# A DLRM tower on one core: layers as single fp32 products, longer rings, and turns in three transposes

## The chip, the cores and the metric

The kernel runs on one core of a Trainium2 chip. Its time is the time of one execution on the device in microseconds (us); the median of the runs shown is used. Names used below: PE is the engine of the matrix products (PEld its weight loads), DVE the vector engine, ACT the scalar engine, POOL the GpSimd engine, SP the sync engine, whose queue issues most of the plain transfers.

## The reference, cut to what matters

```python
e = stack([tbl_f[ids[:, f]] for f in range(26)], axis=1)      # 2048 samples x 26 rows of 128 floats
combined = concatenate([dense[:, None, :], e], axis=1)        # 27 features a sample
inter = einsum('bfd,bgd->bfg', combined, combined)            # 27 x 27 products a sample
z = concatenate([dense, inter[:, iu, ju]], axis=1)            # 351 pairs above the diagonal
h = concatenate([z, dense], axis=1)                           # 607 columns
h = relu(h @ W_top1 + b_top1)                                 # 512
h = relu(h @ W_top2 + b_top2)                                 # 256
y = h @ W_top3                                                # 1
```

All of it is in fp32. Eleven of the 26 tables have 1000 rows; the others have 1250, 12500 or 125000.

## The kernel before

The 2048 samples are cut into 16 tiles of 128, four tiles to a block of 512, so there are four blocks. The features of a sample reach the big array `emb` (feature values on the partitions, samples and features along them) in two ways.

- **Looked up.** The eleven tables of 1000 rows are held on the chip in two parts, high and low (`table_hl`), made in the first block by ACT (`high`, L493) and DVE (`low`, L584). For each of these tables and each block (a step `look`, 44 in all) DVE makes eight one-hot matrices of 128 x 512 (`hots`, L596) from the sample numbers (`lids`, one transfer each), and PE multiplies them with the table, twice for each one-hot (L393, L394). The one-hots stand in a ring of `HOTS = 6`, the numbers in a ring of `LIDS = 2`. ACT places the result in `emb` (L499).
- **Gathered.** For the other 15 features and each tile POOL issues one indirect DMA of 128 rows (L370), 60 in a block, 240 in all. They land in `rows`, a ring of `ROW_SLOTS = 5` groups of up to four features; the last group of a tile has three gathered features and the dense one, brought by SP (`drow`). PE transposes a group (`embed`, L404), ACT places it (L509). At the start of each block POOL waits until all grams of the block before are done (`wait(pool, grams_done, t)`, L363).

When a block is complete, PE makes the 27 x 27 products of each tile (`gram`, L424, 64 products of two samples each in a tile), alternately in `mix_ps` and `emb_ps`. DVE transposes each tile's result in 32 x 32 squares (`turn`, four instructions of 32 partitions, L614) into `turned`, of which there are two. Gram t waits for turn t-2. ACT copies the pairs wanted out of `turned` (`pairs`, L518 to L525). Then PE transposes the pairs back (`z`, L436), and the layers follow: `l1` in four parts c = 3 (dense), 0, 1, 2, `l2`, and `l3`.

In `l1` and `l2` each operand is held as a high and a low part of type fp32r, and each product is made of three: high x high, low x high and high x low (L454 to L456, L471 to L473). ACT makes the high part, DVE subtracts it from the value to get the low part: of the weights (`weights`, L571 to L643), of the dense features (L507, L604), of z (L542, L623) and of the first hidden layer (L549, L550, L629). `l3` (L479) is made in plain fp32.

`turned` and `pairs` lie in the memory of the one-hot ring, so the first `hots` of a block waits until z of the block before is done (L592).

The order of the work on each engine is written out: every step gets a nominal time with `at(...)`, all steps are sorted by it, and each engine runs its own steps in that order, waiting on semaphores. A nominal time only orders; it does not delay. POOL alone runs outside of this list. SP's queue holds the table loads, the numbers (`lids`), the dense rows (`drow`) and the weights, in this order of nominal times.

Of the kernel before, what the change touches and what calls it, by code (L numbers as in the profile page):

```python
# [5 lines left out]
BATCH, DIM, TABLES = 2048, 128, 26  # L6
# [3 lines left out]
FEATURES = TABLES + 1  # L10
# [12 lines left out]
BAND = 5  # L23
# [23 lines left out]
def dlrm_tower(nc, dense, ids_gathered, ids_looked_up, tables, w1_dense, w1_pairs, b1, w2, b2, w3, out):  # L47
# [16 lines left out]
    ROW_SLOTS = 5  # L64
# [7 lines left out]
    HOTS = 6  # L72
    LIDS = 2
    EMB_BANKS = 4
    Z_SLOTS = H1_SLOTS = 2
    PAIR_SLOTS = 4
# [50 lines left out]
    for b in range(BLOCKS):  # L127
# [5 lines left out]
        at(last_rows + 4.4, "gram", first + 2)  # L133
        at(last_rows + 4.5, "turn", first + 1)
        at(last_rows + 4.6, "pairs", first)
        at(last_rows + 8.5, "gram", first + 3)
        at(last_rows + 8.6, "turn", first + 2)
        at(last_rows + 8.7, "pairs", first + 1)
        at(last_rows + 12.7, "turn", first + 3)
        at(last_rows + 12.8, "pairs", first + 2)  # L140
        at(last_rows + 16.9, "pairs", first + 3)
        after = ends(b)
        at(after + 0.1, "l1", b, 3)
        for c in range(3):
            at(after + 6.5 + 0.1 * c, "z", b, c)
            at(after + 8.5 + 3.0 * c, "l1", b, c)
        for n in range(N1):
            at(after + (15.0 + 0.7 * n if n < H1_SLOTS else 19.6 + 2.2 * (n - H1_SLOTS)), "h1", b, n)
# [20 lines left out]
    for b in range(1, BLOCKS):  # L169
        t = b * IN_BLOCK  # L170
        assert STEP_NO["l1", b - 1, 3] < STEP_NO["embed", t, len(GROUP[t]) - 1]

    ctx = ExitStack()
    with ctx:
# [12 lines left out]
        room = sb("room", [128, 2 * (H1_SLOTS + Z_SLOTS) * BLOCK])  # L187
        h1h = nc.alloc_sbuf_tensor_at("h1h", [128, H1_SLOTS, BLOCK], fp32r, offset=room_at)
        h1l = nc.alloc_sbuf_tensor_at("h1l", [128, H1_SLOTS, BLOCK], fp32r, offset=room_at + H1_SLOTS * BLOCK * 4)
        z_at = room_at + 2 * H1_SLOTS * BLOCK * 4  # L190
        zh = nc.alloc_sbuf_tensor_at("zh", [128, Z_SLOTS, BLOCK], fp32r, offset=z_at)
        zl = nc.alloc_sbuf_tensor_at("zl", [128, Z_SLOTS, BLOCK], fp32r, offset=z_at + Z_SLOTS * BLOCK * 4)
        h2 = nc.alloc_sbuf_tensor_at("h2", [128, N2, BLOCK], fp32, offset=z_at)
        w1_stage = nc.alloc_sbuf_tensor_at("w1_stage", [128, 5, HIDDEN1], fp32, offset=room_at)
        w2_stage = nc.alloc_sbuf_tensor_at("w2_stage", [128, N1, HIDDEN2], fp32, offset=room_at + 5 * HIDDEN1 * 4)
# [7 lines left out]

        hot_at = nc.sbuf_base
        hot = sb("hot", [128, HOTS, BLOCK], fp32r)
        turned = nc.alloc_sbuf_tensor_at("turned", [128, 2, SIDE, 32], fp32, offset=hot_at)
        pairs = nc.alloc_sbuf_tensor_at("pairs", [128, PAIR_SLOTS, PAIRS], fp32, offset=hot_at + 2 * SIDE * 32 * 4)
        lids = sb("lids", [128, LIDS, BLOCK], i16)
        dense_h = sb("dense_h", [128, BLOCK], fp32r)
        dense_l = sb("dense_l", [128, BLOCK], fp32r)  # L210
        w1h = sb("w1h", [128, 4, HIDDEN1], fp32r)
        w1l = sb("w1l", [128, 4, HIDDEN1], fp32r)
        w2h = sb("w2h", [128, N1, HIDDEN2], fp32r)
# [475 lines left out]
```

## Time and profile before

| | |
|---|---|
| median of 3 runs | 446.96 us (442.75 to 448.31) |
| profiled execution | 446.08 us, span 444.3 us |
| busy, share of the span | PE 82%, PE weight load 67%, DVE 58%, ACT 37%, POOL 60% |
| granted clock of PE, mean | 0.942 of full speed |
| chain that ended last | POOL 42%, PE 28%, issue 14%, DVE 9%, ACT 4%, DMA 3% |
| DMA moved | 30.76 MB, mean 69 GB/s |

The span runs from the first to the last instruction on the profiled core; the execution's own time is 1.8 us longer. A busy share is an average over blocks and stages. PE instructions overlap, so that a sum of their durations is more than their time; the distance from one start to the next says what one costs. The chain is followed back from the last instruction: at each step to what released it. "Issue" is time in which the engine waited for nothing that the profile shows.

### The profile page before, as it was taken

Reading aid. Unit: us, or ns where it says so; the run is one execution under the profiler, and the core shown is the slowest. Engines: PE = TensorE matmul, PEld = TensorE weight load, DVE = VectorE, ACT = ScalarE, POOL = GpSimd, SP = SyncE. Lnnn points to the kernel's source line nnn. Section 1 sums busy time; section 2 is a strip of 40 time slices with the busy share of each in tenths; the row PEclk is TensorE's granted clock in tenths of the full one; section 3 lists DMA queues with packets and bytes.
Section 4 is the critical chain, followed back from the end, with each engine's and each line's share of the span. In section 5 each row is a group of like instructions: output and inputs, shape, how many; then the busy total and the mean of one; then the engine's idle time right before and its main releaser. Section 6 shows DMA issues by size and latency. Waiting matters only on the chain.

```text
span 444.3 us, 8222 instructions
## 1 busy us (share of the span) xinstructions
PE 364.8 (82%) x3404; PEld 298.1 (67%) x3404; DVE 258.5 (58%) x481; ACT 162.2 (37%) x358; POOL 265.1 (60%) x248
## 2 busy tenths in 40 slices
PE   7719977368789999958789999958789999968786
PEld 7517756257668787748668777757668787757663
DVE  3728994408745678606855677607754678508721
ACT  3405653312315544412325534322415544412423
POOL 7878887740577778750477777750477778750000
PEclk9968996969989999969999999969999999969999
DMA  7982121210122222220012223220022223210000
GB/s 245 392 231 72 55 66 56 68 49 3 31 58 73 65 78 66 81 62 4 25 49 77 65 81 81 79 60 3 27 63 68 69 76 78 65 43 3 1 1 0
DMA packets 19873, 30.76 MB, mean 69 GB/s; under 512 B 5657, under 2 KB 13977, under 8 KB 19836
## 3 DMA queue, kind: packets, MB, share of 16 engines
q0 software_dynamic: 7680, 15.74, 12.8%
q1 hardware_dynamic: 12148, 14.48, 10.4%
q8 instruction: 27, 0.44, 0.4%
q14 instruction: 10, 0.08, 0.1%
q10 hardware_dynamic: 8, 0.01, 0.0%
HBM read 30.21 MB, written 0.01 MB: 68 GB/s over the span
## 4 chain that ended last, share of the span: by engine, by line
POOL 42%; PE 28%; issue 14%; DVE 9%; ACT 4%; DMA 3%; POOLq 0%; ACTq 0%
POOL rows L370 42%; DVE turned L614 8%; PE emb_ps L424 5%; PE mix_ps L424 5%; PE emb_ps L393 3%; DMA rows<-table,gather_ids 3%; PE emb_ps L394 3%; PE emb_ps L404 3%; PE mix_ps L454 2%; PE mix_ps L455 2%; PE mix_ps L456 2%; PE mix_ps L471 1%; PE mix_ps L473 1%; PE mix_ps L472 1%; PE emb_ps L436 1%
## 5 line engine op out<-in xcount | busy, mean ns | idle before, releaser
L370 POOL DMA_INDIRECT rows<-table,gather_ids x240 | 264.2, 1101 | 130.2 <-issue 70.7
L596 DVE TENSOR_SCALAR hot<-lids,row_number 128x512 fp32r<-128x512 int16 x352 | 152.0, 491 | 41.5 <-PE emb_ps L394 23.1
L393 PE MATMUL emb_ps<-hot,table_hl 128*128 128x512 f32 x352 | 145.2, 413 | 21.2 <-DVE hot L596 21.0
L394 PE MATMUL emb_ps<-hot,table_hl 128*128 128x512 f32 x352 | 139.7, 397 | 0.0
L393 PEld LDWEIGHTS emb_ps<-hot,table_hl 128*128 128x128 f32 x352 | 67.5, 192 | 43.2 <-issue 14.2
L499 ACT ACTIVATE emb<-emb_ps 128x512 f32<-128x512 f32 x44 | 50.6, 1151 | 85.4 <-PE emb_ps L394 85.4
L394 PEld LDWEIGHTS emb_ps<-hot,table_hl 128*128 128x128 f32 x352 | 67.6, 192 | 12.1
L509 ACT ACTIVATE emb<-emb_ps 128x512 f32<-128x512 f32 x64 | 44.4, 694 | 70.3 <-PE emb_ps L404 70.2
L404 PE MATMUL emb_ps<-ident,rows 128*128 128x128 f32 x256 | 42.8, 294 | 30.4 <-DMA rows<-table,gather_ids 30.4
L404 PEld LDWEIGHTS emb_ps<-ident,rows 128*128 128x128 f32 x256 | 33.2, 151 | 40.4 <-DMA rows<-table,gather_ids 34.1
L604 DVE TENSOR_TENSOR dense_l<-emb_ps,dense_h 128x128 fp32r<-128x128 f32 x16 | 6.2, 389 | 73.5 <-ACT emb L509 73.1
L424 PEld LDWEIGHTS mix_ps<-emb 128*64 128x64 f32 x1024 | 37.0, 160 | 2.2 <-issue 2.1
L424 PE MATMUL mix_ps<-emb 128*64 128x52 f32 x1024 | 38.0, 243 | 0.4
L424 PE MATMUL emb_ps<-emb 128*64 128x52 f32 x1024 | 31.7, 221 | 7.2 <-DVE dense_l L604 5.9
L424 PEld LDWEIGHTS emb_ps<-emb 128*64 128x64 f32 x1024 | 30.8, 138 | 8.5 <-ACT emb L509 6.8
L614 DVE STREAM_TRANSPOSE turned<-emb_ps 32x832 uint32<-32x832 uint32 x32 | 33.5, 1046 | 0.8
L614 DVE STREAM_TRANSPOSE turned<-mix_ps 32x832 uint32<-32x832 uint32 x32 | 33.4, 1042 | 0.5
L518 ACT ACTIVATE pairs<-turned 128x110 f32<-128x110 f32 (+4 forms) x80 | 13.3, 242 | 53.1 <-DVE turned L614 53.1
L629 DVE TENSOR_TENSOR h1l<-mix_ps,h1h 128x512 fp32r<-128x512 f32 x16 | 11.0, 690 | 27.6 <-ACT mix_ps L550 27.6
L623 DVE TENSOR_TENSOR zl<-emb_ps,zh 128x512 fp32r<-128x512 f32 (+1 forms) x12 | 7.9, 686 | 25.0 <-ACT zh L542 25.0
L454 PE MATMUL mix_ps<-zh,w1h 128*128 128x512 f32 (+1 forms) x48 | 20.0, 416 | 0.7 <-DVE zl L623 0.5
L455 PE MATMUL mix_ps<-zh,w1l 128*128 128x512 f32 (+1 forms) x48 | 19.2, 400 | 0.0
(49 smaller groups left out, 257.8 us busy)
## 6 DMA issues: line engine op xcount, KB each, us to landing
lids<-ids_looked_up SPq DMA_DIRECT2D x44, 128.0 KB, 3.0
raw<-table SPq DMA_DIRECT2D x11, 512.0 KB, 10.7
rows<-table,gather_ids POOLq DMA_INDIRECT x240, 2.5
rows<-dense SPq DMA_DIRECT2D x16, 64.0 KB, 2.0
w_stage<-w_pairs SPq DMA_DIRECT2D x2, 256.0 KB
w_stage<-w_dense SPq DMA_DIRECT2D x2, 256.0 KB
w_stage<-w SPq DMA_DIRECT2D x1, 512.0 KB
w_stage<-w_pairs SPq DMA_DIRECT2D x1, 190.0 KB
```

What stands on the lines that cost most here:

```text
L370: pool.indirect_dma_start(out=rows[:, use % ROW_SLOTS, q, :], out_offset=None, in_=tables[GATHERED[g]], in_offset=bass.IndirectOffsetOnAxi ...
L393: pe.matmul(bank[:, :], table_hl[:, i, 0, cols], hot[:, n % HOTS, :], start=(c == 0), stop=False)
L394: pe.matmul(bank[:, :], table_hl[:, i, 1, cols], hot[:, n % HOTS, :], start=False, stop=(c == CHUNKS - 1)).then_inc(hot_used, 1)
L404: last = pe.transpose(emb_bank(use)[:, 128 * q:128 * q + 128], rows[:, n % ROW_SLOTS, q, :], ident[:, :])
L424: last = pe.matmul(gram_ps[t % 2][64 * g:64 * g + 64, col:col + 2 * SIDE], emb[:, at_pair + 1:at_pair + 65], bass.AP(emb, at_pair, [[EMB_W ...
L454: pe.matmul(layer_bank(n), w1h[0:k, c, cols], high, start=(c == 3), stop=False)
L455: pe.matmul(layer_bank(n), w1l[0:k, c, cols], high, start=False, stop=False)
L499: act.activation(bass.AP(emb, i, [[EMB_WIDE, 128], [PAIR_WIDE, BLOCK // 2], [SECOND, 2]]), bank.rearrange("p (u e) -> p u e", e=2), ACT.Co ...
L509: act.activation(bass.AP(emb, at_pair + first, [[EMB_WIDE, 128], [PAIR_WIDE, 64], [SECOND, 2], [1, n]]), bank[:, 0:128 * n].rearrange("p ( ...
L518: act.activation(pairs[:, pair_slot, col:col + BAND * wide].rearrange("p (r s) -> p r s", r=BAND), turned[:, slot, r0:r0 + BAND, r0 + BAND ...
L596: dve.tensor_scalar(hot[:, n % HOTS, :], lids[:, k % LIDS, :], row_number[:, c:c + 1], None, ALU.is_equal).then_inc(hot_ready, 1)
L614: last = dve.transpose(turned[part, t % 2, :, :].rearrange("p r (h q) -> p r h q", h=GRAM_BANKS).bitcast(u32), grams[:, SIDE * (j % 2):SID ...
```

## The change

- `l1` and `l2` become one fp32 product each instead of three fp32r ones. All high and low parts of weights, dense features, z and hidden layer go, and with them the copies of ACT and the subtractions of DVE. The weights are loaded straight into `w1_sb` and `w2_sb`; one addition of DVE is left. The dense part of `l1` reads its columns in `emb`, 59 elements apart, instead of a copy.
- Before ACT overwrites the dense features in `emb`, it waits for the dense part of `l1` of the block before (`dense_used`).
- `turned` and `pairs` get memory of their own, shared with z and the hidden layers. The one-hot ring grows from 6 to 10, the ring of numbers from 2 to 3, the ring of row groups from 5 to 8. The first `hots` of a block no longer waits for z.
- A turn has three transposes: all 128 partitions for the left half, then two of 32 partitions for the right half, written over the first's result, after a wait of DVE for its own first one (`all_turned`).
- The nominal times of `hots`, `look`, `gram`, `turn`, `pairs`, `z`, `l1`, `h1`, `l2`, `h2` and `l3` are new.

```diff
-    ROW_SLOTS = 5
+    ROW_SLOTS = 8
-    HOTS = 6
-    LIDS = 2
+    HOTS = 10
+    LIDS = 3
-        return begins(b) + 9.6 + 5.6 * (i + h / 2)
+        return begins(b) + 4.8 + 5.8 * (i + h / 2)
-        if k and LOOKS[k][1] == 0:
-            at(begins(LOOKS[k][0]) + 7.0, "hots", k, 0)
-        else:
-            at(look_time(k - 1, 1) + 0.02 if k else -6.5, "hots", k, 0)
+        at(max(look_time(k - 1, 1) + 0.02, begins(LOOKS[k][0]) + 4.0) if k else -6.5, "hots", k, 0)
...
-            at(after + 6.5 + 0.1 * c, "z", b, c)
-            at(after + 8.5 + 3.0 * c, "l1", b, c)
+            at(after + 5.0 + 0.1 * c, "z", b, c)
+            at(after + 6.5 + 4.0 * c, "l1", b, c)
...
-            at(after + 19.5 + 2.2 * n, "l2", b, n)
-        at(after + 27.5, "h2", b)
-        at(after + 28.5, "l3", b)
-    for j in range(6):
-        at(58 + 2 * j, "weights", j)
+            at(after + 16.0 + 1.0 * n, "h1", b, n)
+            at(after + 18.6 + 1.8 * n, "l2", b, n)
+        at(after + 25.5, "h2", b)
+        at(after + 27.0, "l3", b)
+    at(58, "weights")
...
+        dense_part = bass.AP(emb, FEATURES - 1, [[EMB_WIDE, 128], [32 * PAIR_WIDE, BLOCK // 64], [SECOND, 2], [PAIR_WIDE, 32]])
...
             def l1(b, c):
...
-                    pe.matmul(layer_bank(n), w1h[0:k, c, cols], high, start=(c == 3), stop=False)
-                    pe.matmul(layer_bank(n), w1l[0:k, c, cols], high, start=False, stop=False)
-                    last = pe.matmul(layer_bank(n), w1h[0:k, c, cols], low, start=False, stop=(c == 2))
+                    last = pe.matmul(layer_bank(n), w1_sb[0:KCH[c], c, 128 * n:128 * n + 128], x,
+                                     start=(c == 3), stop=(c == 2))
...
             def l2(b, n):
+                pe.wait_ge(h1_ready, N1 * b + max(n + 1, N2))
                 for m in range(N2):
-                    cols = slice(128 * m, 128 * m + 128)
-                    pe.matmul(layer_bank(m), w2h[:, n, cols], h1h[:, slot, :], start=(n == 0), stop=False)
-                    pe.matmul(layer_bank(m), w2l[:, n, cols], h1h[:, slot, :], start=False, stop=False)
-                    last = pe.matmul(layer_bank(m), w2h[:, n, cols], h1l[:, slot, :], start=False, stop=(n == N1 - 1))
+                    last = pe.matmul(layer_bank(m), w2_sb[:, n, 128 * m:128 * m + 128], h1_x[:, n, :],
+                                     start=(n == 0), stop=(n == N1 - 1))
...
                 if e == len(GROUP[t]) - 1:
-                    act.activation(by_turn(dense_part(dense_h, t)), by_number(bank[:, 128 * n - 128:128 * n]), ACT.Copy)
+                    wait(act, dense_used, t // IN_BLOCK)
...
             def turn(t):
                 dve.wait_ge(grams_done, t + 1)
                 wait(dve, pairs_done, t - 1)
-                for j in range(4):
-                    part = slice(32 * j, 32 * j + 32)
+                for part, right in ((slice(0, 128), 0), (slice(32, 64), 1), (slice(96, 128), 1)):
                     banks = gram_ps[t % 2][part, :].rearrange("p (h x) -> p h x", h=GRAM_BANKS)
                     grams = banks[:, :, 0:2 * SIDE * IN_BANK].rearrange("p h (q r) -> p r h q", r=2 * SIDE)
                     last = dve.transpose(
                         turned[part, t % 2, :, :].rearrange("p r (h q) -> p r h q", h=GRAM_BANKS).bitcast(u32),
-                        grams[:, SIDE * (j % 2):SIDE * (j % 2) + SIDE].bitcast(u32))
+                        grams[:, SIDE * right:SIDE * right + SIDE].bitcast(u32))
+                    if not right:
+                        last.then_inc(all_turned, 1)
+                        dve.wait_ge(all_turned, t + 1)
                 last.then_inc(turn_done, 1)
```

POOL's code, with its wait at each block, is the same in both. So are the tables' parts and the products of the looks.

## Rows read from the trace of the kernel before

**Rows 1.** Groups of instructions: shapes xcount, busy us, mean ns, idle before, releaser

```profile
L370 POOL DMA_INDIRECT rows<-table,gather_ids x240 | 264.2, 1101 | 130.2 <-issue 70.7 <-PE emb_ps L424 57.3 <-PE emb_ps L404 1.2
L499 ACT ACTIVATE emb<-emb_ps 128x512 f32<-128x512 f32 x44 | 50.6, 1151 | 85.4 <-PE emb_ps L394 85.4
...
L542 ACT ACTIVATE zh<-emb_ps 128x512 fp32r<-128x512 f32 (+1 forms) x12 | 6.7, 595 | 17.8 <-PE mix_ps L456 14.9 <-PE emb_ps L436 3.0
```

**Rows 2.** Waits, POOL for PE: us in total, times, longest

```profile
POOL rows L370 <- PE emb_ps L424: 57.3, 3, 19.4
...
POOL rows L370 <- PE emb_ps L404: 1.2, 4, 0.3
```

**Rows 3.** Windows, the gathers of each block: from:to, length, POOL busy (count)

```profile
2.60:95.90 93.30, 75.28 (x60) 0.86 0.46 145
114.50:197.00 82.50, 64.43 (x60) 0.96 0.25 68
216.20:296.20 80.00, 61.91 (x60) 0.97 0.25 70
315.50:396.10 80.60, 62.55 (x60) 0.97 0.24 66
```

**Rows 4.** Timeline, PE between blocks 0 and 1: start, length, line, [idle before, releaser]

```profile
94.72 5.20 PE L424 MATMUL mix_ps<-emb 128*64 128x52 f32 x128
99.84 0.66 PE L404 MATMUL emb_ps<-ident,rows 128*128 128x128 f32 x4
101.98 3.94 PE L424 MATMUL emb_ps<-emb 128*64 128x52 f32 x128 [1.48 <-DVE dense_l L604]
106.02 3.94 PE L424 MATMUL mix_ps<-emb 128*64 128x52 f32 x128
110.33 3.94 PE L424 MATMUL emb_ps<-emb 128*64 128x52 f32 x128 [0.36 <-DVE turned L614]
```

**Rows 5.** Timeline, ACT, DVE and POOL in the same stretch

```profile
100.72 0.70 ACT L509 ACTIVATE emb<-emb_ps 128x512 f32<-128x512 f32 x1
...
105.96 4.22 DVE L614 STREAM_TRANSPOSE turned<-emb_ps 32x832 uint32<-32x832 uint32 x4
...
114.54 0.94 POOL L370 DMA_INDIRECT rows<-table,gather_ids  x1 [18.65 <-PE emb_ps L424]
```

**Rows 6.** Timeline, the last block's layers on PE and its weight loads

```profile
420.34 1.53 PE L436 MATMUL emb_ps<-ident,pairs 128*128 128x128 f32 x12 [2.57 <-ACT pairs L525]
...
423.90 0.39 PE L454 MATMUL mix_ps<-zh,w1h 128*128 128x512 f32 x1
...
430.50 0.39 PE L456 MATMUL mix_ps<-zl,w1h 95*128 95x512 f32 x1
...
440.22 1.88 PE L479 MATMUL mix_ps<-h,w_sb 128*1 128x512 f32 x4 [1.35 <-ACT h L555]
440.65 0.08 PEld L479 LDWEIGHTS mix_ps<-h,w_sb 128*1 128x1 f32 x1 [0.35 <-issue]
```

**Rows 7.** Timeline, where PE stands idle in block 2

```profile
228.83 0.47 PE L393 MATMUL emb_ps<-hot,table_hl 128*128 128x512 f32 x1 [1.95 <-DVE hot L596]
...
293.94 1.12 PE L404 MATMUL emb_ps<-ident,rows 128*128 128x128 f32 x4 [4.26 <-DMA rows<-table,gather_ids]
```

**Rows 8.** Timeline of block 1, runs of one-hots on DVE and gathers under them

```profile
127.79 4.04 DVE L596 TENSOR_SCALAR hot<-lids,row_number 128x512 fp32r<-128x512 int16 x10
128.27 1.30 POOL L370 DMA_INDIRECT rows<-table,gather_ids  x1 [0.30 <-issue]
...
168.40 7.32 DVE L596 TENSOR_SCALAR hot<-lids,row_number 128x512 fp32r<-128x512 int16 x18
170.54 4.05 POOL L370 DMA_INDIRECT rows<-table,gather_ids  x1 [0.30 <-issue]
```

**Rows 9.** Timeline of block 0, DVE and POOL

```profile
30.87 1.70 DVE L596 TENSOR_SCALAR hot<-lids,row_number 128x512 fp32r<-128x512 int16 x4 [11.90 <-DMA lids<-ids_looked_up]
61.43 4.00 POOL L370 DMA_INDIRECT rows<-table,gather_ids  x1 [0.30 <-issue]
```

More of the change, by code:

```diff
@@ L132, in dlrm_tower @@
         at(last_rows + 0.5, "gram", first + 1)
[L133 to L141, printed above, removed]
+        at(last_rows + 4.1, "gram", first + 2)
+        at(last_rows + 4.2, "turn", first + 1)
+        at(last_rows + 4.3, "pairs", first)
+        at(last_rows + 7.7, "gram", first + 3)
+        at(last_rows + 7.8, "turn", first + 2)
+        at(last_rows + 7.9, "pairs", first + 1)
+        at(last_rows + 11.3, "turn", first + 3)
+        at(last_rows + 11.4, "pairs", first + 2)
+        at(last_rows + 14.6, "pairs", first + 3)
         after = ends(b)
@@ L186, in dlrm_tower @@
         room_at = nc.sbuf_base
[L187 to L195, printed above, removed]
+        room = sb("room", [128, 2 * SIDE * 32 + N1 * BLOCK])
+        turned = nc.alloc_sbuf_tensor_at("turned", [128, 2, SIDE, 32], fp32, offset=room_at)
+        z_x = nc.alloc_sbuf_tensor_at("z_x", [128, 3, BLOCK], fp32, offset=room_at)
+        h2 = nc.alloc_sbuf_tensor_at("h2", [128, N2, BLOCK], fp32, offset=room_at)
+        h1_at = room_at + 2 * SIDE * 32 * 4
+        pairs = nc.alloc_sbuf_tensor_at("pairs", [128, IN_BLOCK, PAIRS], fp32, offset=h1_at)
+        h1_x = nc.alloc_sbuf_tensor_at("h1_x", [128, N1, BLOCK], fp32, offset=h1_at)
+        w1_stage = nc.alloc_sbuf_tensor_at("w1_stage", [128, HIDDEN1], fp32, offset=h1_at)
         table_at = nc.sbuf_base
@@ L242, in dlrm_tower @@
         z_full = sem("z_full")
-        l1_done, h1_full = sem("l1_done"), sem("h1_full")
+        dense_used, h1_full = sem("dense_used"), sem("h1_full")
         l2_done = sem("l2_done")
@@ L441, in l1 @@
                 if c == 3:
[L442 removed]
+                    x = dense_part
                     if b == 0:
[L444 removed]
+                        pe.wait_ge(weights_in, 16 * 9)
+                        pe.wait_ge(w1_sum, 1)
                     pe.wait_ge(turn_done, b * IN_BLOCK + 3)
[L446 removed]
                 else:
[L448 removed]
@@ L564, in l3 @@
                 act.dma_start(out[b * BLOCK:(b + 1) * BLOCK, :].rearrange("s o -> o s"), y_rows[:, :]).then_inc(y_out, 16)
-            def weights(j):
-                act.wait_ge(weights_in, 16 * 9)
-                if j == 3:
-                    act.wait_ge(w1_sum, 1)
-                if j < 4:
-                    act.activation(w1h[:, j, :], w1_stage[:, j, :], ACT.Copy).then_inc(w_high, 1)
-                else:
-                    half = slice(2 * (j - 4), 2 * (j - 4) + 2)
-                    act.activation(w2h[:, half, :], w2_stage[:, half, :], ACT.Copy).then_inc(w_high, 1)
             run({"high": high, "look_out": look_out, "embed": embed, "pairs": pair_copies, "z": z,
-                 "h1": h1, "h2": h2_out, "l3": l3, "weights": weights})
+                 "h1": h1, "h2": h2_out, "l3": l3})
             act.wait_ge(y_out, 16 * BLOCKS)
@@ L652, in _ @@
             dve.wait_ge(const_ready, 2)
-            run({"low": low, "hots": hots, "embed": embed, "turn": turn, "z": z, "h1": h1, "weights": weights})
+            run({"low": low, "hots": hots, "turn": turn, "weights": weights})
 def kernel(**inputs):
```

142 lines of the change are left out of this document (34 added, 108 removed).

## The prediction

> **What bounds the kernel now.** I read the chain of waits first: POOL's gathers are its largest part, though POOL is busy only 60% of the span. The groups of instructions say why: 240 gathers of 1.10 us with some 0.3 us of issue behind each, 264.2 + 70.7 us, and nearly all the rest of POOL's idle time, 57.3 us, is three waits for the last gram of a block [rows 1, 2]. The full ring of rows held POOL for only 1.2 us in all [rows 2]. So a block lasts as long as its 60 gathers plus one pause: in block 1 82.5 us of gathers [rows 3] and then about 19 us. The windows of the gathers show that their pace is not constant. Sixty undisturbed gathers would take 60 x (0.94 + 0.31) = 75 us; blocks 1 to 3 need 82.5, 80.0 and 80.6 and block 0 needs 93.3 [rows 3]: 7.5, 5, 5.6 and 18.3 us are lost.
>
> The timeline between two blocks shows the pause [rows 4, 5]. PE runs gram 0 (5.20 us), the transposes of the last group, waits 1.48 us until ACT has placed that group and DVE has made the low part of the dense features, then runs grams 1 and 2. Gram 3 waits 0.36 us for turn 1, which DVE starts when gram 1 ends and which takes 4.22 us. Gram 3's end lets POOL go on (at 114.54).
>
> PE is close behind. In block 2 it has only three idle stretches of weight: about 2.6 us before z, as in the last block [rows 6], 1.95 us before the first look, and 4.26 us for rows just before gram 0 [rows 7]. The last one is the margin by which PE is not the bound.
>
> **The layers.** An fp32r product of 512 columns costs (430.50 - 423.90) / 29 = 0.228 us from start to start (29 steps between these two starts), three cost 0.68. `l3` is plain fp32: two instructions for each product, 440.65 - 440.22 = 0.43 us apart, so 0.86 us for a product [rows 6]. That row has a stationary operand of one column; the new ones have 128. I take 0.86, since a load of 128 columns fits in 0.228 us today; bounds 0.86 and 1.0. So the change makes PE's part longer, not shorter: 16 products in `l1` and 8 in `l2`, 24 x (0.86 - 0.68) = 4.2 us a block. In blocks 0 to 2 this is off the path as long as the margin lasts. The new order helps: the first look and its one-hots no longer wait for z, and stand in the bubble before z, so most of the 2.6 + 1.95 us of early idle time is filled. Margin after: 4.26 + about 4 - 4.2, again about 4 us. PE does come late in the first 40 us of a block, when looks, `l1` and `l2` are interleaved; five slots of rows would then fill (POOL needs about 5.3 us a group), eight (42 us) do not. So the longer ring of rows gains nothing by itself; it keeps the cover.
>
> **The pause.** Without the dense low part gram 1 starts when ACT's placing ends: 100.72 + 0.70 = 101.42, without even the 0.39 us copy that today delays it. It starts at about 101.3 instead of 101.98: 0.65 us earlier [rows 4, 5]. Turn 1 starts with gram 1's end and has three transposes of 1.05 us and a wait for itself. The trace shows no transpose of 128 partitions; every other operation on DVE costs by its columns, so I take 1.05 (bounds 1.05 and 2 x 1.05). The self-wait is a semaphore hop; I take 0.1 (bounds 0 and 0.3). A turn is then 3.25 us instead of 4.22, less than gram 2's 3.94, and gram 3 follows gram 2 without its 0.36 us. Gram 3 ends 0.65 + 0.4 = 1.05 us earlier, and PE alone now sets it. Three pauses: **-3.2 us**.
>
> **The tail.** In the last block z starts when turn 3 and its pair copies are done: 1.05 + 0.97 = 2.0 us earlier. From z to `l3` it takes 440.22 - 420.34 = 19.9 us today [rows 6]; after: 1.5 of z, 12 x 0.86 = 10.3, 8 x 0.86 = 6.9, one relu of about 0.7 and hops, 19.5 to 19.6. Of ACT's two last relus the first now runs beside the last product. Twelve products of c = 0, 1, 2 and eight of `l2` are 3.5 us dearer and the waits for low parts that go are 3.8 us. Tail: **-2.3 us**.
>
> **The pace of the gathers.** Under a run of one-hots DVE starts one every 0.407 us (7.32 us for 18), and gathers take 1.3 us instead of 0.94; once in block 1 one took 4.05 us, to within 0.1 us of the end of an unbroken stretch [rows 8]. In block 0 it happened at 61.43 too, for 4.00 us [rows 9]. With PE in step DVE waits between one-hots and loses little for POOL. The run of 18 came from DVE catching up: before it DVE had waited over 2 us for ACT to make the dense low part, a wait that goes. I take the 4.05 us gather back to 1.3: -2.7. Against it, the ring of 10 starts empty in each block, while POOL has just restarted: 10 one-hots and 4 that the first look consumes, 14 x 0.407 = 5.7 us unbroken instead of 4.04 [rows 8], one gather more at +0.34, +1.0 in three blocks. Sum: **-1.7 us**, bounds +9 and -8 (below).
>
> The Trainium skill, page "SBUF — State Buffer", section "SBUF: two separate sides", says that GpSimd cannot write its descriptors while a vector operation in a two-port mode holds the shared port pair, and that the one that starts first has the pair for the whole instruction. By that rule every one-hot can delay a gather by itself, and longer runs are a danger, not a help; the trace agrees in the 4.05 us, but most gathers under a run get through with 0.34 us.
>
> **Block 0.** DVE's 11.90 us wait for the third list of numbers shrinks, as three lists are now loaded at the start: DVE comes one look (8 x 0.407 us and a low part) further ahead, so its long saturated stretch ends earlier. The same work is spread otherwise; I take 0 (bounds -6, if the 4 us gathers vanish, and +4). The weight parts that ACT and DVE no longer make at 58 to 70 us save nothing on the path: POOL waits for neither. The SP queue has one wait fewer (for the zeroed stage) and issues the same transfers; `lids` and `drow` are issued earlier, since their rings are longer. ACT's new wait for `dense_used` stands some 20 us after the product that it waits for; queued behind it are placings only, cost 0. ACT's first pair copies wait for the addition of the weights near 58, cost 0 at 106.
>
> **Sum.** Against the profiled execution: 446.08 - 3.2 - 2.3 - 1.7 = 438.9 us. That execution lies 0.9 us under the median of the runs, which scatter by 5.6 us; I forecast **439.0 us**, with 435 to 443 as this case's own range (chance 0.57).
>
> **Rivals.**
> *More comes from the pace* (0.18). If DVE, freed of low parts, is seldom in a long run, block 0 loses the excess of gathers such as that at 61.43 (two of them, 2.7 us each) and PE, arriving with less idle time before gram 0, runs it at full clock, 3.94 instead of 5.20 us [rows 4]. For it: the rows at 61.43 and 170.54. Against: the granted clock is low in gram 0 since PE idles 4.26 us before it, and that margin stays by my count. Time: 439 - 5.4 - about 1 = 433.
>
> *The fill of the long ring starves POOL* (0.08), the case on the other side. Place: the first 6 us after turn 3 of each block. If one gather there lasts to the run's end, as at 170.54, it takes up to 5.7 us instead of 1.3 and the 1.0 counted above: about +3.5 us in each of three blocks, 439 + 10.5 = 449.5, slower than the 446.96 before. It decides from an average delay of 2.7 us in a block. Against: the run of 10 at 127.79 cost its gathers only 0.3 us each.
>
> *The dense operand is slow and PE becomes the bound* (0.08). It is read 59 elements apart. ACT takes 1151 ns to write 512 columns so spread and 595 to write them packed [rows 1]. If PE slows by the same 1.93, the four products of c = 3 take 6.7 us instead of 3.4; with the 4.2 us that is 7.5 us more against 4.26 of late idle time. If the early idle time isn't filled, each of three blocks grows by 3.2 us, and the tail by 2, since c = 3 then ends after z could start: 439 + 9.7 + 2 = 451. Against: an fp32 product takes four times as long as its 512 columns at full clock, so the reads are slow already, and with filled bubbles only the tail's 2 us remain.
>
> The Trainium skill, page "Advanced Engine Details and Errata", section "SBUF Cachelines", says that accesses which go to another 16-byte line each time pay a penalty and that two hits on a line are needed to hide it. By it the dense part of `l1` is slower than the others; no row before shows PE with such an operand.
>
> *The change doesn't do what it says* (0.04): the 128-partition transpose costs 2.1 us or more, a turn is again 4.3 us; 0.4 of the pause and 1 of the tail go, 441.5. The remaining 0.05 is spread on both sides.
>
> **How the numbers follow.** Predicted 439.0. Range 431.5 to 447: it takes in the forecast's own range, the rival of 433 with scatter and half of the slower ones. What a measurement here can tell from no change is about 2%: faster begins at 438.0. Of the forecast case some 0.35 lies below that (0.20), the 433 case nearly all (0.17), the rest 0.03: faster 0.40. Slower means over 455.9; the two slow rivals reach that only with their upper ends, 0.07. Same 0.53.
>
> **What would show it.** Right: fp32 products 0.86 us from start to start, transposes of about 1.05 us at 128 partitions, gram 3 starting directly behind gram 2, POOL's waits at blocks near 17.6 us instead of about 19, gathers of blocks 1 to 3 between 79 and 81 us, z to `l3` 19.5 us. Wrong: POOL waiting for the transposes of PE (L404) for microseconds, PE without its idle time before gram 0, a pair of c = 3 instructions over 0.9 us, or gathers of 4 us and more behind each turn 3.

## The result and the profile after

The changed kernel has a median of 429.4 us in ten runs (427.66 to 433.78), the kernel before 446.92 us in ten (442.75 to 449.02). The ratio is 0.9638, with an interval of 0.9595 to 0.968. I had forecast 439.0 us with a range of 431.5 to 447, so the gain is about twice what I expected and the time lies below the range. Timed twice more, both times on one chip, the same kernel had 0.9724 (0.9659 to 0.9789) and 0.9699 (0.965 to 0.9748). A ratio compares the means of undisturbed executions, so it is not quite the quotient of the two medians.

The page of the changed kernel, busy us by engine:

```profile
span 430.4 us, 7915 instructions
PE 381.6 (89%) x3308; PEld 275.5 (64%) x3308; DVE 224.0 (52%) x414; ACT 145.5 (34%) x320; POOL 260.9 (61%) x248
PEclk9986979859999999999999999999999999999999
PE 53%; POOL 32%; issue 9%; DMA 3%; ACT 2%; POOLq 0%
```

PE is busier than before, though 14 us of span are gone, and the chain of waits has turned from POOL (42%) to PE (53%). The mean granted clock is 1.00 of full speed from the end of the first gram 0 (99.51 us) to the last instruction. In the kernel before it was 0.64 to 0.73 over each gram 0; PE had stood idle for 3.66 to 4.26 us shortly ahead of each.

The gathers of each block (from:to, length, POOL busy, count; then PE's granted clock, DMA share, GB/s) answer to [rows 3]:

```profile
2.80:95.40 92.60, 74.56 (x60) 0.84 0.48 148
112.60:192.10 79.50, 61.44 (x60) 1.00 0.27 70
208.10:287.50 79.40, 61.35 (x60) 1.00 0.26 70
303.70:384.30 80.60, 62.60 (x60) 1.00 0.23 63
```

Block 1 gathers 3 us faster than before, block 2 half a us, block 3 not at all. The timeline of PE at the end of block 1 (start, length, line, idle before and its releaser), which answers to [rows 4] and [rows 7]:

```profile
190.08 0.66 PE L374 MATMUL emb_ps<-ident,rows 128*128 128x128 f32 x4 [1.07 <-DMA rows<-table,gather_ids]
190.66 3.94 PE L393 MATMUL mix_ps<-emb 128*64 128x52 f32 x128
194.54 0.66 PE L374 MATMUL emb_ps<-ident,rows 128*128 128x128 f32 x4
196.04 3.94 PE L393 MATMUL emb_ps<-emb 128*64 128x52 f32 x128 [0.85 <-ACT emb L469]
199.79 3.93 PE L393 MATMUL mix_ps<-emb 128*64 128x52 f32 x128
```

The same place in the kernel before:

```profile
194.75 1.12 PE L404 MATMUL emb_ps<-ident,rows 128*128 128x128 f32 x4 [3.66 <-DMA rows<-table,gather_ids]
195.79 5.79 PE L424 MATMUL mix_ps<-emb 128*64 128x52 f32 x128
```

And two windows, 3.9 us of gram 0 before and gram 0 after (from:to, length, busy PE, PE loads, DVE, ACT, POOL, then the granted clock: 0.50 is the level of 1.2 GHz, 1.00 that of 2.4 GHz):

```profile
195.79:199.69 3.90, 3.90 (x75) 3.90 (x74) 0.00 (x0) 0.67 (x1) 0.94 (x1) 0.50 0.19 55
190.66:194.60 3.94, 3.94 (x130) 3.88 (x130) 0.00 (x0) 0.67 (x1) 1.08 (x2) 1.00 0.13 37
```

Gram 0 takes 3.94 us. Before, the same 128 instructions took 5.79 us in this block. PE idles 1.07 us ahead of them, not 3.66 us, and the low clock does not come. Gram 1 waits 0.85 us, not 1.48, and now for ACT's placing alone.

PE has a new wait in the middle of blocks 1 to 3, 2.2 us each time, for the last relu of the layers, which ACT makes behind the placing of a look:

```profile
156.91 1.88 PE L439 MATMUL mix_ps<-h,w_sb 128*1 128x512 f32 x4 [2.22 <-ACT h L508]
```

From these two traces the 13.9 us of span are made up so, each from the starts and ends of grams and gathers: grams 0 of the four blocks 22.0 to 17.1 us, -4.9; the gap between grams 0 and 1, 2.07 us four times, to 1.43, 1.44, 1.94 and 1.44, -2.0; grams 1 to 3 from their first start to their last end, 12.29 to 12.49 us, now 11.41 to 11.84, -2.9; from POOL's start in a block to gram 0, -0.7, -3.2, -0.8 and -0.4, -5.1; the tail behind the last gram 3, 29.8 to 30.6, +0.8. The sum is -14.1; the rest is at the start. These are one execution of each kernel.

The last block's tail, which answers to [rows 6]:

```profile
399.74 7.29 PE L420 MATMUL mix_ps<-emb,w_sb 128*128 128x512 f32 x8
406.84 1.49 PE L405 MATMUL emb_ps<-ident,pairs 128*128 128x128 f32 x12
408.17 10.54 PE L420 MATMUL mix_ps<-z_x,w_sb 128*128 128x512 f32 x24
418.56 7.03 PE L431 MATMUL mix_ps<-h_x,w_sb 128*128 128x512 f32 x16
426.36 1.88 PE L439 MATMUL mix_ps<-h,w_sb 128*1 128x512 f32 x4 [0.78 <-ACT h L508]
```

The dense part of `l1`, eight instructions, takes 7.29 us; the 24 of the other parts take 10.54, 0.43 each. The dense part takes 2.1 times as long for each instruction, and z has to wait for it.

### The profile page after: what moved, and what is told of

Its sections match the earlier page's. It is cut to its first block, busy times and chain, and to the rows that moved or that the text cites. A ratio compares the mean times of both kernels' runs of the same rounds, so it can differ in the third digit from the quotient of the medians.

```text
span 430.4 us, 7915 instructions
## 1 busy us (share of the span) xinstructions
PE 381.6 (89%) x3308; PEld 275.5 (64%) x3308; DVE 224.0 (52%) x414; ACT 145.5 (34%) x320; POOL 260.9 (61%) x248
## 4 chain that ended last, share of the span: by engine, by line
PE 53%; POOL 32%; issue 9%; DMA 3%; ACT 2%; POOLq 0%
POOL rows L340 32%; PE mix_ps L420 12%; PE emb_ps L363 8%; PE emb_ps L364 8%; PE emb_ps L393 7%; PE mix_ps L393 6%; PE mix_ps L431 5%; PE emb_ps L374 4%; DMA rows<-table,gather_ids 3%; PE mix_ps L439 1%; PE emb_ps L405 1%; ACT h L508 1%; ACT emb L469 1%; DMA gather_ids<-ids_gathered 0%; POOLq L168 0%
## 5 line engine op out<-in xcount | busy, mean ns | idle before, releaser
L536 DVE TENSOR_SCALAR hot<-lids,row_number 128x512 fp32r<-128x512 int16 x352 | 159.8, 504 | 93.9 <-PE emb_ps L364 84.0
L363 PE MATMUL emb_ps<-hot,table_hl 128*128 128x512 f32 x352 | 154.1, 438 | 6.7 <-DVE hot L536 6.7
L364 PE MATMUL emb_ps<-hot,table_hl 128*128 128x512 f32 x352 | 140.2, 398 | 0.0
L546 DVE STREAM_TRANSPOSE turned<-mix_ps 32x832 uint32<-32x832 uint32 (+1 forms) x24 | 25.2, 1049 | 62.8 <-PE mix_ps L393 62.4
L420 PE MATMUL mix_ps<-z_x,w_sb 128*128 128x512 f32 (+1 forms) x96 | 43.2, 595 | 0.0
L393 PE MATMUL mix_ps<-emb 128*64 128x52 f32 x1024 | 32.9, 226 | 0.0
L546 DVE STREAM_TRANSPOSE turned<-emb_ps 32x832 uint32<-32x832 uint32 (+1 forms) x24 | 25.2, 1050 | 12.6 <-PE emb_ps L393 12.2
L420 PEld LDWEIGHTS mix_ps<-z_x,w_sb 128*128 128x128 f32 (+1 forms) x96 | 17.6, 190 | 18.6 <-issue 18.2
L431 PE MATMUL mix_ps<-h_x,w_sb 128*128 128x512 f32 x64 | 29.4, 592 | 0.0
L420 PE MATMUL mix_ps<-emb,w_sb 128*128 128x512 f32 x32 | 29.1, 1066 | 0.0
L431 PEld LDWEIGHTS mix_ps<-h_x,w_sb 128*128 128x128 f32 x64 | 11.7, 190 | 10.5 <-issue 10.1
```

The source lines that it names most:

```text
L363: pe.matmul(bank[:, :], table_hl[:, i, 0, cols], hot[:, n % HOTS, :], start=(c == 0), stop=False)
L364: pe.matmul(bank[:, :], table_hl[:, i, 1, cols], hot[:, n % HOTS, :], start=False, stop=(c == CHUNKS - 1)).then_inc(hot_used, 1)
L393: last = pe.matmul(gram_ps[t % 2][64 * g:64 * g + 64, col:col + 2 * SIDE], emb[:, at_pair + 1:at_pair + 65], bass.AP(emb, at_pair, [[EMB_W ...
L420: last = pe.matmul(layer_bank(n), w1_sb[0:KCH[c], c, 128 * n:128 * n + 128], x, start=(c == 3), stop=(c == 2))
L431: last = pe.matmul(layer_bank(m), w2_sb[:, n, 128 * m:128 * m + 128], h1_x[:, n, :], start=(n == 0), stop=(n == N1 - 1))
L536: dve.tensor_scalar(hot[:, n % HOTS, :], lids[:, k % LIDS, :], row_number[:, c:c + 1], None, ALU.is_equal).then_inc(hot_ready, 1)
```

## The experiments

Three theories stand behind the expectations. **Clock theory:** what I had not forecast is gram 0 at full clock, because the new PE work fills the idle time ahead of it. **Ring and order theory:** the longer rings or the new order make the blocks shorter by themselves. **Layers theory:** the end of the low parts is the gain itself. Experiments 1 to 4 ran on one chip, 5 to 8 on a second, 9 to 12 on a third and 13 to 15 on the second again, each group beside the kernel before; across groups ratios to it are compared, and single traces for the pieces.

**1. b_fill.** In the kernel before, products for nothing ahead of the last group but one:

```diff
                 use, n = ("embed", t, e), GROUP_NO[t, e]
+                if t % IN_BLOCK == IN_BLOCK - 1 and e == len(GROUP[t]) - 2:
+                    for _ in range(FILL):      # 16
+                        pe.matmul(mix_ps[:, 0:128], ident[:, :], ident[:, :], start=True, stop=True)
```

> The kernel before, with 16 products of 128 columns that PE makes for nothing, just ahead of the last group but one of each block (the place of its 4 us wait for rows). Clock theory (the gain that I had not forecast is gram 0 running at the full clock, as PE no longer stands idle ahead of it): the four grams 0 take 3.94 us instead of 5.20, 5.79, 5.70 and 5.32, their starts stay, 6 us less in all, 441. Ring theory (the gain comes from the longer rings and the order, and the length of gram 0 only goes with them): gram 0 may get shorter, but the time stays within 1 us of 446.9.

Measured: ratio 0.992 (0.988 to 0.9959), 439.32 us against 443.93. All four grams 0 take 3.94 us in the trace. PE at the end of block 1:

```profile
190.64 0.66 PE L408 MATMUL emb_ps<-ident,rows 128*128 128x128 f32 x4
191.22 3.94 PE L428 MATMUL mix_ps<-emb 128*64 128x52 f32 x128
195.09 0.66 PE L408 MATMUL emb_ps<-ident,rows 128*128 128x128 f32 x4
197.23 3.94 PE L428 MATMUL emb_ps<-emb 128*64 128x52 f32 x128 [1.48 <-DVE dense_l L608]
```

Useless work alone makes the kernel faster, so the idle time ahead of gram 0 is what costs the clock. The gain is 3.5 us by the ratio, not 6. The trace, which is of the fastest of the ten runs, has a second thing: the gathers of block 1 take 79.9 us, not 82.4, with all low parts still made, and from POOL's start to gram 0 the four blocks together are 4.9 us shorter than in the trace before. That is as much as the 5.1 us of the changed kernel, so the faster gathers there are no proof that the missing low parts made them so.

**2. a_packed.** The dense features copied by ACT out of `emb` into a packed array, and `HOTS = 9` for the room:

```diff
+                if e == len(GROUP[t]) - 1:
+                    act.wait_ge(emb_placed, placed["embed", t, e])
+                    c0 = t % IN_BLOCK * TILE
+                    act.activation(dense_x[:, c0:c0 + TILE].rearrange("p (g e q) -> p g e q", g=2, e=2),
+                                   bass.AP(emb, at_pair + FEATURES - 1,
+                                           [[EMB_WIDE, 128], [32 * PAIR_WIDE, 2], [SECOND, 2], [PAIR_WIDE, 32]]),
+                                   ACT.Copy).then_inc(dense_ready, 1)
...
-                    x = dense_part
+                    x = dense_x[:, :]
+                    pe.wait_ge(dense_ready, (b + 1) * IN_BLOCK)
```

> The changed kernel, but ACT copies the dense features from emb into a packed array after placing them, and the dense part of l1 reads that (one-hot ring 9 instead of 10 for the room). Stride theory: the eight instructions of the dense part take 3.45 us instead of 7.28, as those of the other parts. Clock theory for the time: PE is 3.8 us earlier in each block, stands idle some 5 us ahead of gram 0 again, and gram 0 of blocks 1 to 3 goes back to 5.2 to 5.8 us, +4.9; the tail wins 2.4 us, since z need not wait for the dense part; sum 432. Rival (the clock is high for another reason): gram 0 stays at 3.94, 427.

Measured: ratio 0.9639 (0.9583 to 0.9695), 426.94 us. PE in block 2 and at the start of the last tail:

```profile
282.14 1.09 PE L376 MATMUL emb_ps<-ident,rows 128*128 128x128 f32 x4 [3.44 <-DMA rows<-table,gather_ids]
283.16 5.04 PE L395 MATMUL mix_ps<-emb 128*64 128x52 f32 x128
...
395.89 3.70 PE L423 MATMUL mix_ps<-dense_x,w_sb 128*128 128x512 f32 x8
400.63 1.53 PE L407 MATMUL emb_ps<-ident,pairs 128*128 128x128 f32 x12 [1.03 <-ACT pairs L498]
```

The stride costs 3.6 us a block: 3.70 against 7.29. Yet the ratio is that of the changed kernel, and the time is the 427 us of the rival, not 432. PE, now earlier, idles 3.44 us in block 2 and its gram 0 is back at 5.04 us. In blocks 1 and 3 it idled 2.09 and 2.19 us and gram 0 stayed at 3.94, where I had expected the low clock in all three. The idle time was 2.1 to 3.4 us, not the 5 that I had counted; the tail is 28.3 us instead of 30.6.

**3. a_rows5.** `ROW_SLOTS = 5` in the changed kernel.

> The changed kernel with 5 slots of row groups instead of 8. Cover theory (8 slots only keep PE's lateness from reaching POOL): in the trace of the changed kernel POOL starts a group up to 1.7 us before the group five back is transposed, in blocks 1 and 2, less in 3; so POOL waits 1.7, 1.6 and 0.5 us for L374 and the kernel is 2 to 4 us slower, 431.5 to 433.5. Ring theory (rows ahead are what made blocks 1 to 3 shorter): 5 us and more, 435 or above.

Measured: ratio 0.9844 (0.9796 to 0.9892), 437.22 us: some 9 us slower than by the changed kernel's first ratio. That is over the cover theory's range and in the ring theory's (435 or above). POOL's waits (total, times, longest), and for comparison that of the changed kernel:

```profile
POOL rows L340 <- PE emb_ps L374: 7.8, 6, 2.3
```

```profile
POOL rows L340 <- PE emb_ps L374: 1.2, 4, 0.3
```

POOL stands for nearly 2 us more once in each of blocks 1 to 3, 6 us in all. The rows come later by that, PE idles 3.31 and 2.92 us ahead of the grams 0 of blocks 1 and 2, and both fall to 5.49 us, 3.1 more in all. So the trace shows the cover theory's mechanism, with the clock behind it that the theory left out; the number alone would have spoken for its rival. The trace does not have all of the 9 us: its span is 6.5 us longer than the changed kernel's. A trace of one kernel gives the stall of another only by its margins: I had read 1.7 us and it was 2.0 in all three.

**4. a_old_order.** The nominal times of the kernel before in the changed one.

> The changed kernel with the nominal times of the kernel before for hots, look, gram, turn, pairs, z, l1, h1, l2, h2 and l3. Order theory (the new order fills the idle stretches of 2.6 and 1.95 us after each turn 3, and without it PE is too late for the rows): PE needs 4.5 us more ahead of gram 0 where it has 1 to 2 us of idle time, so blocks 1 to 3 grow by 2.5 to 3.5 us each, about 438. Rival (the order is of no weight, the freed memory alone lets DVE run ahead): within 1 us of 429.4.

Measured: ratio 0.9759 (0.9712 to 0.9807), 433.18 us. The time lies between the two expectations, and the reason that I gave is wrong. PE is not too late for the rows; it idles more ahead of gram 0, not less. PE at the end of block 1:

```profile
190.37 0.66 PE L374 MATMUL emb_ps<-ident,rows 128*128 128x128 f32 x4 [3.00 <-DMA rows<-table,gather_ids]
190.95 5.49 PE L393 MATMUL mix_ps<-emb 128*64 128x52 f32 x128
```

All four grams 0 of that trace are slow (6.36, 5.49, 5.49, 5.05). What the new order does is to move idle time: in this trace PE idles 3.00, 2.88 and 2.95 us ahead of the grams 0 of blocks 1 to 3 and not at all for the relu (L508) there. In the changed kernel it idles 2.2 us for that relu in the middle of the block and 1.07, 1.11 and 2.00 us ahead of gram 0. The totals are close, 3.0 against 3.3 us in block 1; the place differs, and with it gram 0.

**5. after_again.**

> The changed kernel itself, so that the others of this call stand beside it on one chip. Ratio to the kernel before 0.96 to 0.97, as in its first timing (0.9638). In the trace, gram 0 of blocks 1 to 3 at 3.94 us wherever PE idles under 2.7 us ahead of it.

Measured: 0.9724 (0.9659 to 0.9789), 432.35 against 445.83 us, just over the ratio expected. Grams 0 of blocks 1 to 3 take 3.94 us, behind 2.46, 0.65 and no idle time.

**6. a_turn4.** Four transposes of 32 partitions in the changed kernel.

> The changed kernel with the four transposes of 32 partitions of the kernel before. Theory of my forecast (turn 1 late for gram 3): gram 3 waits 0.36 to 0.4 us again in each of four blocks, +1.6 us; in the tail z waits for the dense part of l1, which ends 7.3 us after gram 3 where the turn and pairs need 4.2 + 1.4, so nothing is lost there: 429.4 + 1.6 = 431 on the first chip, ratio to the changed kernel 1.004. Rival (a turn's length counts in full in pause and tail): +2.6 and more, 1.006 or above.

Measured: 0.983 (0.9755 to 0.9904), 1.1% over the changed kernel beside it, where the rival had 0.6% or more; the two intervals overlap. The profiled execution, at 442.4 us, was the slowest of its four, so only lengths inside a block are read: grams 1 to 3 take 12.29 us in three blocks, where they take 11.41 with three transposes. I had counted 0.4 us for this; it is 0.88: gram 3 waits 0.67 us for turn 1, and without a wait PE starts it about 0.2 us before the end of the last. That would be 3.5 us in four blocks. The rest of the 1.1% is not traced to a place.

**7. a_rings6_2.** One-hot ring 6, number ring 2, row ring 8.

> The changed kernel with one-hot ring 6 and number ring 2, row ring 8 kept. Theory (one-hots are never what blocks 1 to 3 wait for, DVE is ahead with 6 too): only block 0 differs, where DVE waits for the third list of numbers until 31 us; POOL sets the end of block 0 in both cases: within 1.5 us of the changed kernel. Rival (the one-hot ring carries a part of the gain): PE waits for L536 after each l1 and l2 part, gram 0 some us later in each block, 4 us and more slower.

Measured: 0.9783 (0.9715 to 0.9851), 3.5 us over the changed kernel beside it; the intervals overlap. In its trace block 0 gathers in 93.2 us, two of the grams 0 take 5.49, and gathers of blocks 1 and 2 take 81.1 and 81.4 us. PE does not stand waiting for one-hots, so the rival's mechanism is not there. The two slow grams 0, behind 2.29 and 2.72 us of idle time, are 3.1 us; why the rows come later in this trace stays open.

**8. a_layers_only.** The layers alone: rings 5, 6, 2, four transposes, old nominal times. One more part of the change stays: `turned` and `pairs` have memory of their own, so the first `hots` of a block does not wait for z.

> The changed layers alone: rings 5, 6 and 2, four transposes and the nominal times of the kernel before. Theory (single fp32 products and the strided dense operand cost PE 8 us a block, the rings and the order make the gain): POOL is held by the ring of 5 about 2 us or more in each block, grams 0 run at the low clock, gram 3 waits for turn 1; the sum of the parts measured alone, +9.2 of the row ring, +5.4 of the order, +1.6 of the turns, gives 428 + 16 = 444, near the kernel before (ratio 0.99 to 1.01). Rival (taking the low parts away is the gain itself): ratio under 0.975.

Measured: 0.985 (0.9773 to 0.9927), 437.45 us, against 0.9724 of the whole change beside it. The ratio lies between the theory's 0.99 and the rival's 0.975: some 1.5 of the 2.8% come without the rings, the order and the turns. The parts do not add up: 444 was expected. The ring of 5 does not hold POOL (0.3 us in all), where it held POOL 7.8 us in experiment 3. Between these two the order differs, and the one-hot and number rings and the turns as well; that it is the new order that needs the ring of 8 is my reading and not shown. In the profiled execution, 432.03 us, PE in block 1:

```profile
189.26 0.65 PE L374 MATMUL emb_ps<-ident,rows 128*128 128x128 f32 x4 [2.75 <-DMA rows<-table,gather_ids]
189.84 3.94 PE L393 MATMUL mix_ps<-emb 128*64 128x52 f32 x128
```

In this execution the layers, with that memory, bring gram 0 of blocks 1 to 3 to 3.94 us, and its span, 430.2 us, is that of the changed kernel's trace. It is the fastest of the four. Two others, at 439.06 and 439.78 us, show a mean granted clock of 0.945 and 0.949 where the profiled one has 0.964: behind idle stretches of 2.5 to 2.8 us, as here, gram 0 is probably not at full clock in every execution.

**9. b_turn3.** The kernel before with three transposes alone.

> The kernel before with turns in three transposes, nothing else. By my forecast's terms: a turn is 3.25 us instead of 4.22 (1.05 each and 0.1 for the wait for itself), gram 3 no longer waits 0.36 us (four blocks, 1.5 us), z of the last block starts 1 us earlier on top: 2.5 us less, ratio 0.994. Rival (a transpose of 128 partitions costs more than one of 32): ratio 1.00 or above, and 2 us for the first of a turn.

Measured: 0.9967 (0.9926 to 1.0009); it can't be told from no change, and the interval also holds the 0.994 expected. The groups of instructions by form (busy, mean ns) show what a transpose costs:

```profile
L613 DVE STREAM_TRANSPOSE turned<-emb_ps 32x832 uint32<-32x832 uint32 x16 | 16.8, 1049 | 0.4
L613 DVE STREAM_TRANSPOSE turned<-emb_ps 128x832 uint32<-128x832 uint32 x8 | 8.4, 1049 | 6.6 <-PE emb_ps L424 6.6
```

128 partitions cost what 32 do. Grams 1 to 3 take 11.41 us in all blocks. What that brings is partly eaten in this trace by two gathers of 4.2 and 4.1 us under the first run of one-hots of blocks 1 and 3.

**10. a_packed_fill.** Experiments 1 and 2 together on the changed kernel, with 8 products in blocks 1 to 3.

> The changed kernel with the packed dense features, and 8 products of 128 columns for nothing (16 in block 0) ahead of the last group but one of each block. Clock theory: gram 0 is 3.94 us in all four blocks whatever PE's margin is, where the packed kernel had 5.11 and 5.04 in blocks 0 and 2; 1 to 3 us less than it, ratio 0.957 to 0.962. Rival (the filling makes PE late for the rows by what it takes, 1.7 us a block): ratio 0.966 or above.

Measured: 0.9677 (0.9613 to 0.9742), in the rival's range and over the clock theory's. Gram 0 of block 0 went to 3.94 us, but in block 2 the filling stood behind 1.67 us and before 2.24 us of idle time, and gram 0 took 5.49. A fixed filling in a place with a varying gap is no cure.

**11. a_free_pool.** Without POOL's wait for the grams of the block before:

```diff
-                if t % IN_BLOCK == 0:
-
-                    wait(pool, grams_done, t)
```

> The changed kernel without POOL's wait for the last gram of the block before; the ring of 8 alone holds POOL. POOL theory (the pause of 17 us in POOL's work is what a block's length comes from, as my forecast had it): rows are always there, blocks 1 to 3 shrink to what PE needs, and that is well under 95 us: 10 us less or more. PE theory (in the changed kernel PE has only 1 to 2 us of idle time a block, with the strided dense part in it): blocks 1 to 3 shrink by 2 us each, 423 to 426, ratio 0.95 to 0.96.

Measured: 0.963 (0.9541 to 0.9718), 428.73 us. With the pause of 17 us gone, little or nothing is won against the changed kernel's three ratios (0.9638 to 0.9724); it did not run beside this one. The ring holds POOL now; its waits:

```profile
POOL rows L337 <- PE emb_ps L371: 42.1, 12, 6.3
```

Blocks 2 and 3, from gram 3 to gram 3, take 93.7 and 95.4 us in its trace, where the changed kernel takes 95.6 and 96.4. By these traces PE is the bound of the changed kernel to within 2 us a block; all that it still idles in blocks 2 and 3 here is the 2.2 us for the relu.

**12. a_packed_free_pool.** Both.

> Packed dense features and no POOL wait at the blocks. PE theory: with PE the bound, the 3.8 us of the packed dense part now count in full in each block, on top of 2 us for the pause: about 90 us a block, 412 to 416, ratio 0.925 to 0.935. Rival (something else holds the blocks, as gathers starved by the one-hots, which now run through the grams too): not under 0.95.

Measured: 0.9354 (0.9267 to 0.9441), 417.92 us against 445.18: the fastest kernel of this study, a little over the range expected. The window from the last gram 3 but one to the last (from:to, length, busy PE, PE loads, DVE, ACT, POOL, clock, DMA):

```profile
297.50:389.90 92.40, 89.07 (x819) 65.68 (x817) 53.27 (x100) 34.76 (x83) 40.03 (x40) 0.98 0.16 43
```

Now the time of PE counts for the most part: the packed operand, worth nothing in experiment 2, saves PE 3.6 us a block, and blocks 1 to 3, from gram 3 to gram 3, take 90.7, 92.3 and 92.3 us in place of 93.8, 93.7 and 95.4, and the tail 2.4 us less. I had expected 90. PE still idles 2.2 us in each block for the relu; neither kernel ran without that wait.

**13 to 15.** What was still open was whether the slow dense operand helps or costs, both kernels on one chip.

> The changed kernel once more, as the measure for the packed one beside it: ratio 0.96 to 0.972.

Measured: 0.9699 (0.965 to 0.9748), 430.93 us.

> The packed dense features once more, now on the same chip as the changed kernel. Clock theory: PE idles some 2 to 3.5 us ahead of gram 0 instead of 0.7 to 2.5, so one or two of the four grams 0 fall to 5 us and more, which takes back 1 to 3 of the 2.4 to 3 us that the tail wins: 0 to 2 us faster than the changed kernel. Rival (the strided operand costs in every block): 8 us and more faster.

Measured: 0.9712 (0.9632 to 0.9791), 434.31 us. Its runs spread from 428.58 us upward, those of the changed kernel from 429.53 to 432.01. The rival's 8 us are not there; nor is a gain. In the profiled execution, the slowest at 436.86 us, PE idles 3.33, 3.73 and 4.28 us ahead of the grams 0 of blocks 1 to 3, and all four grams 0 take 5.49 to 5.95 us. In the trace of the same kernel in experiment 2, at 426.05 us, two of four were at 3.94; 4.5 of the 11 us between the two executions are grams 0, most of the rest is the pace of the gathers.

a_layers_packed is experiment 8 with the packed operand of experiment 2.

> The layers alone (rings 5, 6 and 2, four transposes, old nominal times) with packed dense features: PE has 3.8 us more idle time a block than with the strided ones. Clock theory: it idles 4 us and more ahead of gram 0 in every block, so all grams 0 take 5 us and more, as in the kernel before; what is left of the gain is the pause (0.65 us a block), the gathers' pace in block 1 and a tail that is a few us shorter: ratio 0.98 to 0.99. Rival (the gain of the layers has nothing to do with idle time): ratio under 0.975, grams 0 of blocks 1 to 3 at 3.94.

Measured: 0.9874 (0.9806 to 0.9941), 438.43 us, and no run under 438.3; this is what the clock theory expected. PE in block 1:

```profile
190.59 1.11 PE L376 MATMUL emb_ps<-ident,rows 128*128 128x128 f32 x4 [3.97 <-DMA rows<-table,gather_ids]
191.63 5.97 PE L395 MATMUL mix_ps<-emb 128*64 128x52 f32 x128
```

All four grams 0 are slow (5.62, 5.97, 6.14, 4.91), with 3.8 to 4.0 us of idle time just ahead. Against experiment 8 PE's dense products became faster, by 3.6 us a block, and ACT has one copy more for each tile. In the two traces grams 0 of blocks 1 to 3 are together 5.2 us longer, so faster products ahead of a wait for rows came with slower grams. That is a pair of single executions: the ratios, 0.9874 and 0.985, can't be told apart, and two of the four runs of experiment 8 have about this kernel's time and granted clock.

## Why the prediction was wrong

**What bounds the kernel: right for before, and right in its margin's size.** I had named 4.26 us of idle time ahead of gram 0 as what keeps PE from being the bound, and priced the new products at 4.2 us a block more; they take 0.43 us an instruction, as taken, but for the dense part. With these and the slow dense part PE is the bound to within 2 us a block (experiment 11).

**The step that failed is the margin that "stays".** I wrote that the margin after is again about 4 us, since the early idle stretches are filled, and left gram 0 at its old price of 5.2 to 5.8 us in the sum. I had written down that the row of 5.20 us was one at a low clock, and put the gain into a rival of 0.18, with 1.3 us for one gram. In the changed kernel the slow dense operand, which I had made a rival of its own on the slower side, takes 3.8 us more a block than the 3.45 counted and eats the margin: 1.07, 1.11 and 2.0 us are left. The sign that I had named for it, a pair of c = 3 instructions over 0.9 us, came, at 1.8 us. It is not all: a 2.2 us wait for the relu (L508) came up in the middle of the block, which my count put at nothing, and with the operand packed (experiment 2) the margin was 2.1 to 3.4 us, not 4. The two errors belong together. The rival's price was nearly right (7.29 us against 6.7), its sign was not: the idle time that it ate was costing the clock. The grams 0 gave 4.9 us that my sum did not have, all of it in blocks 1 to 3. Experiment 1 shows it by filling the idle time and nothing else; the traces of experiment 8 and of a_layers_packed agree.

**The pause: right in mechanism, too small.** The gap before gram 1 fell by 0.6 us in three of four blocks, as taken, and by 0.1 in the fourth. Grams 1 to 3 shortened by up to 0.88 us a block, not 0.4.

**The pace of the gathers: half right.** The 4.05 us gather under the run of 18 did not come back, and the fill of the ring of 10 costs what I took for it. DVE and POOL in block 1 of the changed kernel:

```profile
115.62 4.25 DVE L536 TENSOR_SCALAR hot<-lids,row_number 128x512 fp32r<-128x512 int16 x10
...
116.37 1.25 POOL L340 DMA_INDIRECT rows<-table,gather_ids  x1 [0.30 <-issue]
117.92 1.28 POOL L340 DMA_INDIRECT rows<-table,gather_ids  x1 [0.30 <-issue]
119.50 1.18 POOL L340 DMA_INDIRECT rows<-table,gather_ids  x1 [0.31 <-issue]
```

From POOL's start to gram 0 the four blocks are 5.1 us shorter where I had 1.7. Of that, 3.2 us are in block 1. Experiment 1 has the same pace there with all low parts made, and experiment 9 has two 4 us gathers at block starts, so this is in part how the instructions happen to fall in one execution, and I can't put a share of the median on it. The cause of these 3.4 us stays open. The starving rival did not come true in the changed kernel; experiment 9 shows that it can.

**The tail: wrong in sign.** Forecast -2.3, of which 1.05 was the pause; behind gram 3 the tail is 0.8 us longer, where I had it 1.25 shorter. From z to `l3` it takes 426.36 - 406.84 = 19.5 us, as worked out. Z itself waits for the dense products, 2.4 us behind the last pair copies. The rival had this at +2.

**The longer row ring: right that it only covers, and that 5 slots are too few in the new order** (experiment 3: three waits of 2.3 us and two slow grams 0). In the old order, with the smaller rings, 5 were enough (experiment 8).

**The turns: right in mechanism.** A transpose of 128 partitions takes 1.05 us, a turn 3.20 us, and the wait for itself is within 0.1 us.

**The slow operand and the 4 us gathers.** With its columns 59 elements apart an fp32 product of 512 columns takes 1.8 us instead of 0.86. The Trainium skill, page "Advanced Engine Details and Errata", section "SBUF Cachelines", says that accesses which go to a different line each time pay a penalty; the trace agrees. The changed kernel's block 0 has a long gather again, 4.79 us at 48.58, which ends 0.1 us behind the end of a run of eight one-hots. The Trainium skill, page "SBUF — State Buffer", section "SBUF: two separate sides", says that GpSimd cannot write its descriptors while a vector operation in a two-port mode holds the shared port pair. This one gather agrees; the three shown above, under a run of ten one-hots, take 1.2 to 1.3 us.

**The sum in one line.** Forecast against the profiled execution -7.2 us, found -13.9: the clock in gram 0 gave 4.9, the gathers 3.4 more than taken, grams 1 to 3 some 1.3 more, the gap before gram 1 gave 0.6 less, and the tail took 2.1 more. The gathers' part is the one whose cause no run shows.

## What to carry to other kernels

Before pricing more or fewer products on TensorE, look at the granted clock of what comes after its idle stretches: while the engine waits for something else, extra work there can be free or better than free (experiment 1), and faster work can be worth nothing (experiments 2, 14 and 15). Where an engine must wait in any case, it matters what comes behind the wait. An operand that is read slowly is worth packing only when the engine is the bound, which here it became with the wait of the gathers taken away: the same edit was worth nothing in one kernel and some 10 us in the other (experiments 2 and 14, and 12 against 11). Parts of a change that were tuned together are not additive; measure each against the whole and alone.

## What the runs showed that I had not expected

- In the traces without filling, the grams 0 with up to 2.1 us of idle time of PE just ahead of them all took 3.94 us, and those with 3.3 us and more all took 4.9 us and more. Between these both occurred: for example 5.49 us behind 2.18, 2.29 and 2.92 us, 3.94 us behind 2.19 and 2.75 us. The idle time just ahead does not decide alone, so no limit can be read from this.
- Sixteen products for nothing in each block made the kernel before 0.8% faster.
- The changed kernel's ratio to the kernel before was 0.9638, 0.9724 and 0.9699 in three timings, the last two on one chip; 0.9% between them is about the size of several effects looked for here.
